# Three expert layers: routing and expert tiles in one program, rows gathered by a slot list instead of scattered

**Trace summary.** The page is one execution under the profiler, slowest core; times in us unless marked ns, Lnnn a source line. Parts: engine busy times, 40 slices in busy tenths (PEclk is TensorE's granted clock), DMA queues, the critical chain, the costliest instruction groups (busy, mean ns, idle before and its releaser), DMA issues. The chain is left out here.

```text
span 2128.6 us, 29463 instructions
## 1 busy us (share of the span) xinstructions
PE 1618.8 (76%) x9342; PEld 1285.9 (60%) x9342; DVE 1100.5 (52%) x3103; ACT 748.1 (35%) x2065; POOL 349.2 (16%) x453
## 2 busy tenths in 40 slices
PE   2999857999688777706959899419999958888365
PEld 1877755777477555605747678417878746555233
DVE  4787553222566677620126554533232346888776
ACT  0332211111111599502213244242121214899343
POOL 4000015000531000141035100250000054011000
PEclk8999958999799999858979999559999979999788
DMA  6100017666210000026841000241221131000001
GB/s 209 68 0 0 0 31 243 212 205 197 74 44 12 1 2 2 24 84 180 250 128 50 1 1 1 61 157 65 81 112 73 56 113 39 2 2 2 1 0 39
DMA packets 72999, 150.09 MB, mean 71 GB/s; under 512 B 17600, under 2 KB 30656, under 8 KB 69824
## 3 DMA queue, kind: packets, MB, share of 16 engines
q1 hardware_dynamic: 53696, 101.62, 14.7%
q0 software_dynamic: 9984, 27.28, 4.0%
q10 hardware_dynamic: 9216, 19.93, 2.8%
HBM read 103.69 MB, written 42.99 MB: 69 GB/s over the span
## 5 line engine op out<-in xcount | busy, mean ns | idle before, releaser
L2547 PE MATMUL x_p_g<-x_xT,x_wf 128*128 128x320 f32 x512 | 141.2, 437 | 1.5 <-ACT x_xT L2576 1.5
L2559 PE MATMUL x_p_o<-x_wp,x_hT 128*128 128x256 f32 x640 | 140.3, 380 | 1.1 <-DVE x_hT L2613 1.1
L2559 PEld LDWEIGHTS x_p_o<-x_wp,x_hT 128*128 128x128 f32 x640 | 120.9, 190 | 19.1 <-DVE x_hT L2613 3.0
L1903 ACT ACTIVATE a_pr<-a_pr,a_negmax 128x256 f32<-128x256 f32 x256 | 127.1, 502 | 7.2 <-POOL a_negmax L1748 4.0
L2588 ACT ACTIVATE x_r<-x_p_g 128x320 f32<-128x320 f32 x128 | 56.0, 437 | 200.8 <-PE x_p_g L2547 200.8
L123 PE MATMUL x_p_o<-x_w,x_hT 128*128 128x256 f32 x448 | 111.5, 391 | 19.7 <-DVE x_hT L954 13.7
L2547 PEld LDWEIGHTS x_p_g<-x_xT,x_wf 128*128 128x128 f32 x512 | 98.4, 192 | 42.4 <-issue 3.3
L2613 DVE TENSOR_TENSOR x_hT<-x_r 128x320 f32<-128x320 f32 x128 | 63.0, 492 | 103.3 <-ACT x_r L2588 103.3
L2327 ACT ACTIVATE a_pr<-a_pr,a_negmax 128x128 f32<-128x128 f32 (+1 forms) x256 | 113.4, 449 | 5.5 <-DVEq L2424 2.3
L115 PE MATMUL x_p_g<-x_xT,x_w 128*128 128x256 f32 x448 | 109.6, 389 | 1.5 <-ACT x_xT L913 1.5
L123 PEld LDWEIGHTS x_p_o<-x_w,x_hT 128*128 128x128 f32 x448 | 80.4, 189 | 41.5 <-DVE x_hT L954 21.4
(11 more groups left out here) (466 smaller groups left out, 3702.0 us busy)
## 6 DMA issues: line engine op xcount, KB each, us to landing
x_w<-L_ffn_experts SPq DMA_DIRECT2D x32, 512.0 KB, 3.7
x_w<-L_ffn_experts SPq DMA_DIRECT2D x56, 256.0 KB, 2.7
slot_results<-x_y ACTq DMA_DIRECT2D x56, 256.0 KB, 2.3
x_xin<-slots SPq DMA_DIRECT2D x48, 256.0 KB, 3.0
slots<-a_zeros SPq DMA_DIRECT2D x8, 1024.0 KB, 11.0
x_wf<-L_ffn_c_fc SPq DMA_DIRECT2D x8, 1024.0 KB, 4.9
x_wp<-L_ffn_c_proj SPq DMA_DIRECT2D x8, 1024.0 KB, 7.0
x_w<-L_ffn_experts SPq DMA_DIRECT2D x24, 257.0 KB, 3.7
```

The lines of the kernel that those rows point to most:

```text
L1903: a.activation(pr[n % 2][:, r, t, :], pr[n % 2][:, r, t, :], ACT.Exp, bias=negmax[n % 2][:, r, t:t + 1], accum_out=rsum[b % 2][:, t, h:h + 1])
L2547: last = pe.matmul(p_g[n % GB][:, 0:HALF], wf[p][:, c, f * P:(f + 1) * P], xT[p][:, c, half * HALF:(half + 1) * HALF], start=(c == 0), sto ...
L2559: last = pe.matmul(p_o[t % 2][:], hT[:, f, t * P:(t + 1) * P], wp[p][:, f, :], start=(f == 0), stop=(f == FC - 1))
```

**Starting point.**

| What | Value |
|---|---|
| Median of 3 runs | 2132.83 us (2131.12 to 2147.04) |
| Profiled execution, its own time | 2130.29 us |
| Span of the profiled execution | 2128.6 us |
| TensorE matmul busy | 1618.8 us (76%) |
| VectorE busy | 1100.5 us (52%) |
| ScalarE busy | 748.1 us (35%) |
| GpSimd busy | 349.2 us (16%) |
| DMA | 150.09 MB, mean 71 GB/s |

**Computes.**

```python
def _L0_ffn_ref(x, gate_w, w1, w2, w3, sw1, sw2, sw3, expert_bias):
    scores = jax.nn.sigmoid((xf @ gate_w.T).astype(jnp.float32))
    _, sel = jax.lax.top_k(scores + expert_bias[None, :], TOP_K)
    top_scores = jnp.take_along_axis(scores, sel, axis=1) * ROUTE_SCALE
    flat_sel = sel.reshape(-1)
    order = jnp.argsort(flat_sel, stable=True)
    scores_sorted = top_scores.reshape(-1)[order]
    tok_idx = order // TOP_K
    expert_ids = flat_sel[order]
    routed = xf[tok_idx]
    routed = (routed.astype(jnp.float32) * scores_sorted[:, None]).astype(x.dtype)
    for e in range(NUM_EXPERTS):
        m = (expert_ids == e)[:, None]
        h = jax.nn.silu(routed @ w1[e].T) * (routed @ w3[e].T)
        out_r = out_r + jnp.where(m, h @ w2[e].T, jnp.zeros((), routed.dtype))
    shared = jax.nn.silu(xf @ sw1.T) * (xf @ sw3.T) @ sw2.T
    out_r = (out_r.astype(jnp.float32) * scores_sorted[:, None]).astype(x.dtype)
    out = shared.at[tok_idx].add(out_r)
...
def _L2_ffn_ref(x, w_g, c_fc, c_proj):
    buf = jnp.zeros((E, capacity, C), dtype=xf.dtype).at[top_idx, rank_c].add(contrib)
    h = jnp.einsum('ecd,edf->ecf', buf, c_fc)
    h = jnp.square(jax.nn.relu(h))
    expert_out = jnp.einsum('ecf,efd->ecd', h, c_proj)
    gathered = expert_out[top_idx, rank_c]
    out = jnp.sum(gathered * probs_masked[..., None], axis=1)
```

**Patch.**

- The buffer of slots is gone, and so are its zeroing in the first stage and the 32 indirect stores per layer. The normalised rows are stored plainly to DRAM during routing.
- A list says for each slot which row it holds. It comes from 32 accumulated products on TensorE of one-hot matrices that VectorE builds: one of the row within a block of 128 slots (in four pieces), one of the block.
- Each tile then gathers its own rows with one indirect load per 128 slots: two per tile in layers 0 and 1, five per expert in layer 2.
- Routing and tiles are one program. In layer 0 the shared expert works from the transposed rows of the routing, between routing's steps, and GpSimd adds its result to the rows. The row weights are applied after the gather.
- Layers 0 and 1 have 23 tiles in place of 24. All loops over tiles are written out.
- In layer 2 the masks are computed between experts.

```diff
...
                     sp.dma_start(W[n][:], kxn(w[n])).then_inc(rest_in, 16)
-                sp.wait_ge(zeroed, 1)
-                n = SLOTS // (P * 8)
-                for j in range(n):
-                    sp.dma_start(buf[j * P * 8:(j + 1) * P * 8, :].rearrange("(p r) d -> p r d", p=P),
-                                 zeros[:]).then_inc(cleared, 16)
-                sp.wait_ge(cleared, 16 * n)
...
-def dispatch(g, sh, buf, sent, scaled=None, scaled_ready=None):
-    for j in range(KT):
-        if scaled is not None and j % SCALED_GROUP == 0:
-            g.wait_ge(scaled_ready, j // SCALED_GROUP + 1)
-        src = sh.xn_all[:, j % NT, :] if scaled is None else scaled[:, j, :]
-        g.indirect_dma_start(out=buf, out_offset=bass.IndirectOffsetOnAxis(
-            ap=sh.slot[:, j:j + 1].bitcast(U32), axis=0), in_=src, in_offset=None).then_inc(sent, 16)
...
-    for j in range(KT):
-        v.tensor_scalar(scaled[:, j, :], sh.xn_all[:, j % NT, :], sh.weight[:, j:j + 1], None, ALU.mult)
-        if j % SCALED_GROUP == SCALED_GROUP - 1:
-            v.drain().then_inc(scaled_ready, 1)
...
+    def gather(self, g, out, i, came):
+        g.indirect_dma_start(out=out, out_offset=None, in_=self.rows, in_offset=bass.IndirectOffsetOnAxis(
+            ap=self.source[:, i:i + 1].bitcast(U32), axis=0)).then_inc(came, 16)
...
+    def tensor_slots(self, pe):
+        pe.wait_ge(self.tile_ready, 1)
+        per = KT // self.LO_CHUNKS
+        for k in range(KT):
+            if k % per == 0:
+                pe.wait_ge(self.row_ready, k // per + 1)
+            last = pe.matmul(self.p_slot, self.in_row[:, k, :], self.in_tile[:, k, :, :], start=(k == 0), stop=(k == KT - 1))
+        last.then_inc(self.slot_ready, 1)
...
+    def scalar_copies(self, a):
+        for b in range(B):
+            a.wait_ge(self.turned_ready, b + 1)
+            if not self.keep and b >= 2:
+                a.wait_ge(self.logit_ready, b - 1)
+            a.copy(self.xT[b if self.keep else b % 2][:], self.turned[b % 2]).then_inc(self.xT_ready, 1)
+            a.dma_start(self.rows.rearrange("(p t) d -> p t d", t=NT)[:, b * ST:(b + 1) * ST, :],
+                        self.xn[:, b * ST:(b + 1) * ST, :]).then_inc(self.xn_stored, 16)
...
+    def vector_place(self, v, between):
...
+            v.tensor_reduce(tf[:], by_choice(big), AXX, ALU.add)
+            v.drain()
+        between(K)
+        v.tensor_scalar(self.hi[:], tf[:], 0.5 - P / 2, 1.0 / P, ALU.add, ALU.mult)
+        v.drain()
+        v.tensor_scalar(self.hi[:], self.hi[:], ROUND, ROUND, ALU.add, ALU.subtract)
+        v.drain()
+        v.scalar_tensor_tensor(self.lo[:], self.hi[:], -float(P), tf[:], ALU.mult, ALU.add)
+        per_slot = [P, KT, self.NH]
+        v.tensor_tensor(self.in_tile[:, :, 0, :], bc(self.tile_iota[:], per_slot),
+                        self.hi[:].unsqueeze(2).broadcast_to(per_slot), ALU.is_equal)
+        v.drain()
+        if self.NV == 2:
+            v.tensor_tensor(self.in_tile[:, :, 1, :], self.in_tile[:, :, 0, :],
+                            self.w2[:].rearrange("p k t -> p (k t)").unsqueeze(2).broadcast_to(per_slot), ALU.mult)
+        v.tensor_tensor(self.in_tile[:, :, 0, :], self.in_tile[:, :, 0, :],
+                        self.token[:].unsqueeze(2).broadcast_to(per_slot), ALU.mult)
+        v.drain().then_inc(self.tile_ready, 1)
+        per = KT // self.LO_CHUNKS
+        for c in range(self.LO_CHUNKS):
+            ks = slice(c * per, (c + 1) * per)
+            v.tensor_tensor(self.in_row[:, ks, :], bc(self.row_iota[:], [P, per, P]),
+                            self.lo[:, ks].unsqueeze(2).broadcast_to([P, per, P]), ALU.is_equal).then_inc(self.row_ready, 1)
...
+    def vector_source(self, v):
+        v.wait_ge(self.slot_ready, 1)
+        v.tensor_copy(self.source[:], self.p_slot[:, 0, :])
+        if self.NV == 2:
+            v.tensor_copy(self.slot_weight[:], self.p_slot[:, 1, :])
+        v.drain().then_inc(self.source_ready, 1)
...
             @block.gpsimd
             def _(g):
-                dispatch(g, sh, buf, sent, scaled, scaled_ready)
+                router.gpsimd(g)
+                if gated:
+                    for b in range(B // 2):
+                        g.wait_ge(y_s, b + 1)
+                        g.tensor_tensor(sh.h[:, b * ST:(b + 1) * ST, :], sh.h[:, b * ST:(b + 1) * ST, :],
+                                        y_shared[:, b, :, :], ALU.add)
+                g.wait_ge(router.xn_stored, 16 * B)
+                g.wait_ge(router.source_ready, 1)
+                for i in range(N):
+                    if i >= NX:
+                        g.wait_ge(turned, i - NX + 1)
+                    for t in range(TB):
+                        router.gather(g, xin[i % NX][:, t, :], i * TB + t, x_in[i % NX])
+                    if gated and i == NX - 1:
+                        for b in range(B // 2, B):
+                            g.wait_ge(y_s, b + 1)
+                            g.tensor_tensor(sh.h[:, b * ST:(b + 1) * ST, :], sh.h[:, b * ST:(b + 1) * ST, :],
+                                            y_shared[:, b, :, :], ALU.add)
...
+                def shared_gate(b):
+                    if b >= 1:
+                        pe.wait_ge(sg_s, b)
+                    for c in range(DC):
+                        last = project(pe, p_g[0][:, c, :], w1[SHARED], router.xT[b], c * P)
+                    last.then_inc(g_s, 1)
...
+                def shared_out(b):
+                    pe.wait_ge(h_s, b + 1)
+                    if b >= 1:
+                        pe.wait_ge(y_s, b)
+                    for t in range(ST):
+                        last = project_rows(pe, p_o[0][:, t, :], hT, w2[SHARED], t)
+                    last.then_inc(o_s, 1)
+                router.tensor_logits(pe)
+                if gated:
+                    pe.wait_ge(ws_in, 16)
+                    for b in range(B):
+                        shared_gate(b)
+                        if b >= 1:
+                            shared_out(b - 1)
+                        shared_up(b)
+                        if b == 1:
+                            router.tensor_counts(pe)
+                        if b == 4:
+                            router.tensor_slots(pe)
+                    shared_out(B - 1)
+                else:
+                    router.tensor_counts(pe)
+                    router.tensor_slots(pe)
...
-                def tile(i, k, p, reused):
+                def shared_hidden(b):
+                    v.wait_ge(sg_s, b + 1)
+                    v.wait_ge(u_s, b + 1)
+                    if b >= 1:
+                        v.wait_ge(o_s, b)
+                    v.tensor_tensor(hT[:], sg[:], p_u[0], ALU.mult).then_inc(h_s, 1)
+                def between(at):
+                    if gated and at in SHARED_AT:
+                        shared_hidden(SHARED_AT.index(at))
+                router.vector_rows(v)
...
+                def scale(i):
+                    v.wait_ge(x_in[i % NX], 16 * TB * (i // NX + 1))
+                    for t in range(TB):
+                        last = v.tensor_scalar(xin[i % NX][:, t, :], xin[i % NX][:, t, :],
+                                               router.slot_weight[:, i * TB + t:i * TB + t + 1], None, ALU.mult)
+                    last.then_inc(scaled, 1)
...
+                if gated:
+                    for b in range(len(SHARED_AT), B):
+                        shared_hidden(b)
+                    scale(0)
+                    scale(1)
...
+    def scalar_head(self, a, h):
+        for j in range(self.N * h, self.N * h + self.N):
+            if j >= self.POWERS:
+                a.wait_ge(self.power_used, j - self.POWERS + 1)
+            a.activation(self.powers[j % self.POWERS][:], self.dist[:], ACT.Exp, scale=self.lnd[:, j:j + 1]
                          ).then_inc(self.power_ready, 1)
...
             @block.gpsimd
             def _(g):
+                router.gpsimd(g)
                 decays.gpsimd(g)
-                dispatch(g, sh, buf, sent)
+                g.wait_ge(router.xn_stored, 16 * B)
+                g.wait_ge(router.source_ready, 1)
+                for e in range(E):
+                    if e >= 2:
+                        g.wait_ge(turned, e - 1)
+                    for t in range(CB):
+                        router.gather(g, xin[e % 2][:, t, :], e * CB + t, x_in[e % 2])
...
+                    if e + 1 < E:
+                        copy_turned(e + 1)
+                    if e >= 1:
+                        store(e - 1)
+                    if e == 0:
+                        decays.scalar_start(a)
+                    elif e < len(HEADS):
+                        for h in range(HEADS[e - 1], HEADS[e]):
...
-                        v.tensor_copy(y[p][:, t, :], p_o[t % 2][:]).then_inc(y_ready, 1)
-                decays.vector(v)
-                for p in range(2):
-                    expert(p, 0, p, False)
-                with v.Fori(1, E // 2) as k:
```

(87 more changed lines are left out.)

842 lines of the change are left out of this document (391 added, 451 removed).

**After the run.** New time over old: 0.9608, so faster.

The changed kernel took 2052.06 us (median of 4 runs) beside 2132.18 us for the kernel before. The ratio is 0.9608, with a 95% interval of 0.9555 to 0.966: faster. The profiled execution took 2052.17 us, with a span of 2050.4 us. One of the four executions took 9100.3 us, for a reason that no trace shows; the other three took 2051.33 to 2052.17 us, and the ratio goes by fast executions alone.

What follows compares the result with a forecast made beforehand. TensorE idles 89 us during scatters in layers 1 and 2; then tiles bound the time. Savings of 30 (layer 1), 28 (layer 2), 31 (layer 0) and 4 us sum to 93 us from 2133 us: 2040 us, range 2005 to 2085 us.

Steps and rivals of the forecast that it cites:

- Layer 1, predicted 30 us: Expert layer 1: removing the 42 us idle stretch saves 25 us after 17 us of new costs, one tile fewer 5.2 us.
- 25 us predicted: Layer 1 before its tiles: 42 us of TensorE idle removed, less 17 us for list and first gathers.
- 5.2 us predicted for the tile: Layer 1 tiles: one tile fewer saves 125/24 = 5.2 us.
- 9.6 us for building the one-hot matrices: Layer 1 routing: two operations of 1472 elements at most 2.0 us each, four of 1024 at most 1.4 us each.
- 3 us for the last products: Layer 1 slot list: the last products add 3 us after the one-hot matrices are built.
- Layer 2, predicted 28 us: Expert layer 2: 47 - 17 - 4 (three more gathers) = 26 us, and a few on the programs' border.
- the masks fit beside experts: Layer 2 experts: masks fit there, as VectorE is busy only 80.07 of 302 us.
- Layer 0, predicted 31 us: Expert layer 0: five shared tiles inside routing and the dropped tile save 39 us, less 8 us now showing.
- 8 us for the list: Layer 0: building and gathering that now show take 8 us off the 39 us saved.
- 4 us for the shared rows no longer loaded back and for the zeroing: Outside the three layers' terms: no loading back of shared rows and no zeroing, together 4 us saved.
- The other side, gathers that land slower than tiles use them: Tiles and experts: 1 KB row gathers land too slowly, kernel at 2264 us; slower by over 1% given 0.03.

**Why the prediction was right.**

The time came out at 2052.06 us where 2040 us was predicted, within the range of 2005 to 2085 us. The three expert layers became 93.2 us shorter in the traces, and an attention between them 15.0 us longer. The main cause of the gain, 59.4 us of it in layers 1 and 2, is the end of the scatter as a stage of its own: GpSimd needed 1.27 us to issue each of 32 indirect stores, and in layers 1 and 2 TensorE stood still for 89 us meanwhile. With 31 of the 32 stores left out of the kernel before, layer 1 became 34.8 us shorter, and layer 2, where the masks then ended last, 20.7 us. The changed kernel gains 32.6 us in layer 1 in spite of its list of slots, and 26.8 us in layer 2, where the masks moved between the experts too. Point by point:

- Layer 1, predicted 30 us: it gained 32.6 us. The first tile was turned 27.5 us earlier in the stage (25 us predicted), and the rest, one tile fewer and shorter waits, gave 5.1 us (5.2 us predicted for the tile). The list was sized at 9.6 us for building the one-hot matrices and 3 us for the last products. Building took 8.2 us, but the products ended 10.6 us behind it, since TensorE was at clock 0.51 (half-clocked, such products take 13.9 us in place of 7.3 us). Fewer steps ahead of it (the slot of each choice is known 37.1 us after the start of routing, where the first scatter had come after 44.9 us) paid for that. The first gather came after 57.6 us: 12.7 us more than the first scatter, as in the sum. This is one mis-sized term offset by another, which is luck.
- Layer 2, predicted 28 us: it gained 26.8 us. That the masks fit beside experts held: from the first product of the first expert to the results it is 294.5 us with them and 294.0 us before, and with all masks ahead of the experts the layer took 373.2 us in place of 362.4 us.
- Layer 0, predicted 31 us, as five shared tiles inside routing (32.5 us) and a dropped tile (6.5 us), less 8 us for the list: it gained 33.8 us, but with other terms. With the shared tiles moved behind the list only 19.8 us of that was lost, 13 us less than the five tiles were counted at. The rest gave 14.0 us where the sum had -1.5 us: the list delayed the first shared tile by 2.6 us, not 8 us, and a shared tile, its rows turned already, took 5.4 us where tiles before came every 6.3 us (these parts are read from traces, and no run separates them). That the layer's sum came out is luck.
- 4 us for the shared rows no longer loaded back and for the zeroing: this term had no run or row behind it, and it brought nothing. The first stage went from 276.2 to 276.7 us, and putting load and addition back left the attention at 353.4 us. Neither lay on the path.
- The step that failed is one that was not in the sum at all: that the stages between stay as they are. The latent attention took 353.3 us in place of 338.3 us. Its TensorE waits about 3 us in each of eight batches, in both kernels. In the changed one the granted clock fell to 0.50 for 6 to 7 us at the end of the last five waits, and each such drop made its batch 3.0 us longer (20.46 in place of 17.45 us); in the traces of the kernel before no wait had so long a drop. With the waits filled by products whose results are not used, the attention took 332.1 us and the kernel 2031.30 us. The work that left this attention is not the cause (353.4 us with it put back). When it starts matters: with copies ahead of it that made layer 0 longer by 5.4 us it took 347.9 us, by 9.6 us 348.9 us, yet by 1.9 us 355.0 us. What makes the first such drop stays open.
- The other side, gathers that land slower than tiles use them, did not come: in layer 1 two gathers followed the next two every 4.65 us, the DMA share was 0.75 against 0.73, and no tile but the first waited for rows, where before 13 waits had cost 4.3 us.

How much of the 15.0 us is due to the change stays open as well. The attention of before took 338.3 and 338.4 us in its two traces, but each is of the quickest execution of its kernel. The kernel before took 2130.29 us in its profiled execution, at a mean granted clock of 0.893, and 2137.40 to 2150.96 us at 0.892 to 0.886 beside the experiments, and no trace shows in which stage those lost the time. The Trainium skill, "TensorE: Matmul & The Clock Gate", under "What's actually happening", says that this clock is set by how busy TensorE has lately been. It also says there that the window in which this is watched is free-running and does not restart with the kernel. The spread of one kernel's clock and time agrees with that; that the attention repeated its length to about 0.1 us in the traces of the same code shows that it is not chance alone. Beside the later experiments the kernel with load and addition put back had a ratio of 0.9577 (0.9543 to 0.9612), 91 us at medians of 2055.68 and 2146.52 us, close to the 93.2 us of the three layers.

**What to carry to other kernels.**

An indirect transfer costs its issue on one engine for every 128 rows, so what counts is how many of them stand ahead of the first work: here the scatter needed all 32 done, the gather by tile only two. A stage that another one hid (the masks under the scatter) must find a new place when the cover goes: ahead of the experts they cost 10.8 us, between them 0.5 us. Where TensorE waits a few microseconds in every round, look at the granted clock of that stretch in both kernels before you compare them, and try to fill the wait: here that was worth 21 us beside the 80 us of the change itself.

**What the runs showed of the hardware.**

- The granted clock fell to 0.50 at or after waits of TensorE of 2.96 us, not all of them; a pair of 128x256 products then took 1.06 us in place of 0.59 us, for 3 to 4 us or for 6 to 7 us. After waits of 0.36 us it did not fall in this part.
- Once a wait had a drop of 6 to 7 us, every later wait of the loop had one too (3 to 6 in a row, in seven kernels), and the batches came every 20.4 to 20.5 us in place of 17.45 us.
- The kernel before ran from 2130.29 us (mean granted clock 0.893) to 2150.96 us (0.887), with no change to its code, and from 2137.40 us (0.892) to 2150.96 us within seven executions of one round.
- 32 accumulated products with 46 columns took 13.86 us at clock 0.50 (905 to 920 us, in the changed kernel), and with 92 columns 13.93 us at clock 0.50 (321 to 335 us, with the shared tiles behind the list) and 7.28 us at clock 1.00 (332 to 340 us, in the changed kernel): at these widths the clock counted, and the number of columns did not.
- Indirect gathers of 128 rows of 1 KB took GpSimd 0.95 us and 0.30 us of gap each, about the same as indirect stores (0.97 and 0.31 us), and the rows of two of them were in use 4.2 us after the first began (920.64 to 924.84 us).
